# The last mix of x one tile earlier, and another pacing of the first eight strip loads

**Trace summary.** How to read it: one execution, slowest core, us unless ns; L and a number is a source line. 1 busy time by engine, 2 the same in 40 slices (tenths; PEclk the granted TensorE clock), 3 DMA queues, 4 the chain that set the end, 5 groups by cost and what they waited for, 6 DMA issues and landing times.

```text
span 259.9 us, 9339 instructions; the slowest of 8 cores (251.7 to 259.9 us)
## 1 busy us (share of the span) xinstructions
PE 224.7 (86%) x4138; PEld 185.3 (71%) x4138; DVE 166.4 (64%) x380; ACT 95.2 (37%) x219; POOL 45.3 (17%) x63
## 2 busy tenths in 40 slices
PE   3648479689996897964959999999999999999995
PEld 3644475587994897964858575658568888888884
DVE  3873985959999999872835984474765694232202
ACT  3625256396445572632103118070247301012000
POOL 1005600032221402110000001600005920007000
PEclk9999777899999999985668999999999999999999
DMA  7999999987632320329989453280200001001011
GB/s 174 301 301 339 285 274 326 316 289 204 164 64 82 92 55 5 67 38 198 135 245 229 173 126 124 59 289 9 63 3 3 3 3 43 3 0 43 0 40 42
DMA packets 19016, 33.83 MB, mean 130 GB/s; under 512 B 1920, under 2 KB 14480, under 8 KB 18848
## 3 DMA queue, kind: packets, MB, share of 16 engines
q1 hardware_dynamic: 12160, 24.49, 32.2%
q10 hardware_dynamic: 6816, 8.75, 13.6%
HBM read 31.06 MB, written 2.17 MB: 128 GB/s over the span
## 4 chain that ended last, share of the span: by engine, by line
PE 56%; DVE 18%; DMA 11%; DVEq 7%; issue 5%; SPq 1%; ACT 1%; POOL 0%; ACTq 0%; POOLq 0%
PE ps L743 18%; PE ps L900 17%; PE ps L865 12%; DMA xin<-in_x 6%; PE ps L830 5%; DVE ps L996 5%; DMA lo_direct<-in_lo 4%; DVE onehot L978 3%; DVEq L995 2%; PE ps L876 2%; DVE x1t L1223 1%; DVE y_sb L1261 1%; PE ps L776 1%; DVE lo_direct L960 1%; DVE front L938 1%
## 5 line engine op out<-in xcount | busy, mean ns | idle before, releaser
L743 PEld LDWEIGHTS ps<-bd,onehot 128*128 128x128 fp8e4 x3072 | 82.7, 98 | 25.8 <-issue 18.0
L743 PE MATMUL ps<-bd,onehot 128*128 128x36 bf16 x3072 | 86.0, 181 | 16.9 <-issue 7.1
L996 DVE COPY_PREDICATED ps<-hi_words,ps 128x384 f32<-128x384 uint8 (+1 forms) x132 | 50.7, 387 | 37.1 <-PE ps L743 29.7
L579 ACT ACTIVATE w<-ps 128x96 f32<-128x96 f32 (+1 forms) x88 | 16.9, 244 | 113.8 <-DVE ps L996 113.5
L900 PE MATMUL ps<-xc,w_hi 128*128 128x512 f32 (+1 forms) x144 | 42.6, 373 | 0.0
L830 PE MATMUL ps<-ht,q_t 128*128 128x256 f32 x256 | 38.0, 308 | 3.0 <-issue 1.6
L830 PEld LDWEIGHTS ps<-ht,q_t 128*128 128x128 f32 x256 | 35.3, 212 | 4.4 <-ACT q_t L546 1.8
L865 PE MATMUL ps<-strips,x1m 128*32 128x512 f32 (+3 forms) x336 | 32.4, 487 | 0.0
L447 POOL TENSOR_TENSOR w_lo<-w,w_hi 128x1024 fp32r<-128x1024 f32 x8 | 19.2, 2431 | 72.9 <-ACT w_hi L605 72.9
L900 PEld LDWEIGHTS ps<-xc,w_hi 128*128 128x128 f32 x144 | 26.1, 189 | 4.4 <-issue 0.2
L900 PE MATMUL ps<-xc,w_lo 128*128 128x512 f32 (+1 forms) x72 | 26.3, 366 | 0.0
(11 more groups left out here) (127 smaller groups left out, 198.6 us busy)
## 6 DMA issues: line engine op xcount, KB each, us to landing
strips<-kpad SPq DMA_DIRECT2D x14, 512.0 KB, 7.7
xin<-in_x SPq DMA_DIRECT2D x8, 512.0 KB, 16.3
w<-in_x SPq DMA_DIRECT2D x8, 512.0 KB, 10.2
q_raw<-in_q SPq DMA_DIRECT2D x4, 768.0 KB, 14.7
lo_direct<-in_lo ACTq DMA_DIRECT2D x2, 960.0 KB, 12.1
lo_words<-in_lo_top ACTq DMA_DIRECT2D x8, 192.0 KB, 4.8
lo_words<-four_dram ACTq DMA_DIRECT2D x8, 192.0 KB, 5.2
hi_words<-in_hi ACTq DMA_DIRECT2D x10, 144.0 KB, 4.8
```

What stands on the lines that cost most here:

```text
L579: last = a.activation(w1[:, l, t:t + 2, s], view[:, :, :, leaf], ACT.Copy)
L743: last = mm(ps[:, 4 + 2 * u + i, k * GO * LW:(k + 1) * GO * LW], onehot[c % 2][:, k, t + i, :], bd[c % 2][:, part, k, :], start=(part == 0 ...
L996: last = v.copy_predicated(view[:, :, :, 0:w], masks[:, l].unsqueeze(3).to_broadcast([P, 2, k, w]), view[:, :, :, w:2 * w])
```

**Timings so far.**

- time, median of 3 runs: 263.7 us (262.2 to 265.03)
- span of the profiled execution, slowest core (7): 259.9 us
- spans of cores 0 to 7 in it: 255.8, 258.6, 253.6, 259.1, 251.7, 257.5, 254.2, 259.9 us
- busy on core 7: PE, DVE, ACT, POOL: 224.7 us (86%), 166.4 (64%), 95.2 (37%), 45.3 (17%)
- core 7, stretch 66 to 96 us: DVE busy, granted clock: 28.01 of 30 us, 1.00
- core 7, stretch 115 to 138 us: PE busy, granted clock, DMA share: 15.70 of 23 us, 0.57, 0.88
- granted clock in that stretch, cores 0 to 6: 0.93, 0.81, 0.96, 0.85, 0.85, 0.85, 0.85
- core 7: strips of channels 0 to 7 issued: from 115.29 to 138.49 us

**Computes.**

```python
# layer 0: a 64x64 mix of the channels per sample, then a 1024x1024 linear layer (6-bit codes)
h = jnp.einsum('bct,bcd->bdt', x, weights[condition])
x = x + jnp.einsum('bsk,nk->bsn', h, (codes - zero_point) * scale) + bias
# layer 1: a long convolution along t for each channel, with a mask by length ...
u_m = x * mask
y = irfft(rfft(u_m, n=2*L) * rfft(kernel, n=2*L))[..., :L]   # kernel from log_dt, C, A
y = (y + u_m * D) * mask
# ... then a 1024x1024 linear layer whose weights come from a 4-bit or an 8-bit table,
# chosen for each row by its norm
x = x + where(norm(y) > 64, y @ w_h.T, y @ w_l.T) + bias
```

**Modification.**

`mix(3)` and its `rows_of_h(3)` stand behind tile 6 instead of tile 7; `turn(3)` and what follows it stay behind tile 7. Of the strips of channels 0 to 7, channels 1, 2 and 3 are each issued once the strip before has landed, and channels 4 to 7 once the strip two before has landed. Before, channels 3 to 7 waited for the strip three before.

```diff
-MIX_AFTER = {3: 2, 7: 3}
+MIX_AFTER = {3: 2, 6: 3}
 TURN_AFTER = {5: 2, 7: 3}
@@
-X_OUT = 3
+PACED = 4
@@ in the loop over the 16 channels d on the SP queue
-                if X_OUT <= d < 8:
-
-                    sp.wait_ge(ld_t[d - X_OUT], 16)
+                if 0 < d < PACED:
+
+                    sp.wait_ge(ld_t[d - 1], 16)
+                elif PACED <= d < 8:
+
+                    sp.wait_ge(ld_t[d - 2], 16)
                 src = bass.AP(tensor=kpad.tensor, offset=d * (P + T) + 1, ap=[[1, P], [1, T]])
                 sp.dma_start(toep(d).rearrange("p k m -> p (k m)"), src).then_inc(ld_t[d], 16)
```

**After the run.** New time over old: 1.012, so slower.

The changed kernel took 267.94 us (median; 263.86 to 277.76) beside 263.19 us (260.42 to 276.41) for the kernel before. The ratio of the two is 1.012, 95% interval 1.0075 to 1.0161: slower by about 1.2%. The range given ahead ended at 265.0 us.

What follows compares the result with a forecast made beforehand. VectorE was taken to bound the stretch around the last mix, and TensorE itself, with stalls and a low clock, the loading of the first strips. 263.7 - 4.2 + 1.5 = 261.0 us, range 257.5 to 265.0.

Steps and rivals of the forecast that it cites:

- The moved mix would bring nothing: Around the last mix: turn starts only about 0.2 us earlier, tile 8 still waits for VectorE's low part; counted 0 us.
- Fewer strips under way would shorten the stalls: While first strips load: TensorE's unnamed stalls of 3.57 and 3.54 us, taken for instruction loading behind strip traffic, should shorten.
- The convolution would start 4.2 us earlier: Convolution's first group: four strips in a row from 115.3 land near 136.5, so it starts about 137.5, not 141.74.
- 1.5 us would be lost again: Of the 4.2 us gained, about 1.5 go to remaining stalls inside the convolution and to core 0, which gains nothing.
- The way to slower that was named: Strip loading: stalls depend on any full DMA traffic, stay 7.1 us; convolution starts some 3 us later; slower-by-over-1% chance 0.18.

**Why the prediction was wrong.**

The main cause of the measured outcome, 1.2% slower, is that TensorE now has to wait for a strip: the four strips which the first group of the convolution needs come one after the other, and the last lands after TensorE has done everything else. On the mean of the eight cores the stalls with no named wait ahead of the convolution fell from 4.8 to 0.7 us, a wait of 6.1 us for the strip took their place, and the low clock behind that wait made the first 32 matmuls take 5.4 instead of 3.5 us. With the wait for the fourth strip taken away, and bytes and pacing left as they were, the kernel took 0.997 (0.991 to 1.002) of the time before, where the whole change took 1.012 and, on another chip, 1.008 (1.003 to 1.013); the mean span of a core was 1.5 us below that of the kernel before instead of 2.1 us above it.

- **The moved mix would bring nothing: right.** The forecast was that the turn could start about 0.2 us earlier and that VectorE's low part would hold tile 8 where it was. The turn started 0.37 us earlier, and VectorE's low part at 83.75 us instead of 83.72. The mix moved alone gave 0.999 of the time (0.995 to 1.003).

- **Fewer strips under way would shorten the stalls: right.** With only the first four loads made serial they fell to 0.7 us too, and in three further executions with both pacings to 1.2 to 1.4 us. That these stalls are instruction loading was assumed; the traces bear it out. They show a pattern: in the profile before, core 7 runs 87 lookup matmuls, 16 of a tile and 25 more between its two stalls, 128 matmuls and their 128 weight loads, 256 instructions. The Trainium skill says that instructions come in blocks of 256 by a DMA queue (Runtime: NRT & Kernel Launch, "Instruction fetch mechanics"); the count agrees with it. The page of the kernel before has that queue:

```profile
PE 224.7 (86%) x4138; PEld 185.3 (71%) x4138; DVE 166.4 (64%) x380; ACT 95.2 (37%) x219; POOL 45.3 (17%) x63
...
q8 instruction: 32, 0.52, 0.8%
```

Its 32 packets are of 16 KB, about one for each 256 of TensorE's 8276 instructions. On core 7 such packets landed at 121.67 and 131.42 us, and the two stalls ended at 122.94 and 132.98. Over all eleven profiles and all cores, each of the 123 such stalls of 0.8 us or more between 112 and 215 us ended 1.05 to 1.61 us after a packet of this queue had landed, while the packets come 6 us apart on the mean (between 112 and 160 us). So what TensorE lacked was instructions. That strip traffic holds them up is read from the fall of the stalls with the pacing; no run left the instruction loading out.

- **The convolution would start 4.2 us earlier, at about 137.5 on core 7: wrong, and this is the step that failed.** It has three faults. First, four serial loads were put at 21.2 us (136.5 less 115.3), from one load that had taken 4.9 us; on core 7 they took about 24.5 us, and the convolution began at 139.67. That one load was not nearly alone, as was said: two more loads were issued from 0.8 us behind it, and the DMA engines were 95% busy from 138 to 143 us. Second, the fourth load is not one in a row: it is issued in the same moment as channel 4's, which waits for the same strip, and took 7.5 us on core 7 where the three before took 6.7, 5.7 and 4.2. Third, the 4.2 us were the difference to 141.74, the start on the one core with the worst stalls of that execution. The metric does go by the worst core, but which core meets many stalls changes from execution to execution, and one core's stalls are not the gain for the kernel: before the change the eight cores took 17.1 to 26.5 us from the first strip to the convolution, 21.9 on the mean, and after it 19.2 to 26.5, 22.5 on the mean. Serial loading at even the forecast 21.2 us would have gained only 0.7 us on the mean, and it makes all cores wait instead of stalling some of them for long.

- **The price of waiting was left out.** The sum took a wait for a strip as the time until it lands. The stalls had cost a low clock, and so does the wait: it was 0.54 on core 7 from 139 to 146 us, and the first 32 matmuls took 6.28 instead of 3.43 us. On the mean that is 1.9 us.

- **1.5 us would be lost again, by stalls inside the convolution and by core 0, which gains nothing: the direction was right, the size was not.** From the first matmul of the convolution to the end a core took 123.1 us instead of 119.4: 1.9 us of the 3.7 are the low clock at its beginning, 0.8 us more stalls, and the last 1.0 us has no cause found; a part may be slow work behind a stall, as on core 4, where the first 32 matmuls of the second group took 4.43 instead of 3.43 us right behind a stall. Letting only channels 4 to 7 load two at a time, with the first four as before, cost 0.8% by itself (ratio 1.004 to 1.012), with no wait for a strip; it left 1.3 us of stalls inside the convolution where there had been 0.7.

- **The way to slower that was named, 266.5 us, had one half right.** It needed the stalls to stay at 7.1 us and the strips to come late. The stalls went on core 7 (0.8 us) and strip 3 came late all the same, for lateness needed only the serial order.

What stays open: the two pacings cost 0.6% and 0.8% alone, and together 0.7%, 0.8% or 1.2%, once nothing (0.999, 0.994 to 1.004), though in that run too the mean span of a core was 1.1 us above that of the kernel before. The intervals are too wide to tell whether the parts add up, and why the pacing of channels 4 to 7 costs anything by itself was not isolated. Two half-size loads in the serial order still took 4.7 and 4.8 us on one core while the DMA engines were 39 to 63% busy, so bytes alone do not set their time; what share is latency and what share the other queue's loads was not measured. Nor was the fourth load run without channel 4's beside it.

**What to carry to other kernels.**

Before loads are made to wait for each other, take the landing time of each from the busy stretch that they will run in, look for other loads that the same event sets off, multiply by their number, and compare with the moment when the consumer gets there on every core. Where the time is that of the slowest of several cores and small stalls fall at random, work out a change on the mean and the spread of all cores, not on the core that was last in one execution. And put a price on any new idle time of TensorE twice: the wait itself, and the low clock behind it.

**What the runs showed of the hardware.**

- Two 256 KB loads in a serial chain took 4.8 and 4.7 us to land on one core, with the DMA engines 39 to 63% busy. Over eight cores of one chip the chain of four took 18.5 us with 256 KB each and 21.0 us with 512 KB each: halving the bytes took off about an eighth.
- The stalls of TensorE with no named wait depend on how much DMA traffic is queued: 4.8 us on the mean with three 512 KB loads under way, 0.7 to 1.4 us in the five profiles with the full loads of the first four strips one at a time and the convolution waiting for all four, 2.4 us with three under way and the first four of half size.
- Each of these stalls of 0.8 us or more, 123 in eleven profiles, ended 1.05 to 1.61 us after a 16 KB packet of TensorE's instruction queue had landed.
- A wait of 8.14 us left TensorE at a granted clock of 0.54 for the work behind it, which took 6.28 us instead of 3.43.
